# A selective scan and a routed dense layer in one kernel: the order of work inside a block changed, with other staging buffers and a tail whose tiles are loaded ahead

### What is the reference?

```python
xc = conv1d(einsum('ed,bld->bel', in_proj_w, ctx), conv_w) + conv_b     # 4 taps
u = silu(xc)                                                            # 1024 channels x 1024
x_dbl = einsum('ke,bel->bkl', x_proj_w, u)                              # 32 rows dt, 16 rows B, 16 rows C
delta = softplus(einsum('er,brl->bel', dt_proj_w, x_dbl[:, :32]) + dt_proj_b)
state = state * exp(delta * A[n]) + (delta * u) * B[n]                  # along l, for n = 0..15
y = sum_n state[n] * C[n] + D * u
x = x + swap(y * silu(layernorm(x)))
x = x + layernorm(x) @ W_base.T + b_base + top2_experts(layernorm(x))   # 8 experts of rank 8
```

### Which lines change?

- TensorE's order in a section: the next state's spread, then all other work, and `add_up` of the product last (before: spread, `add_up`, then the rest). All four matmuls of a front half are issued in one section instead of two in each of two. The dense chain begins one section later, and its eight products for the first output half come in pairs in four sections.
- State 8's drive moves from GpSimd to VectorE in the 12 blocks that have at most one front half: blocks 6, 14, 22, 23 and 24 to 31.
- The pieces of `u` for the reduction are loaded into the context buffer `ctx`, eight at a time, and the next context comes one block later.
- Start: the first `u` tiles are built in four `decay` buffers instead of two of `conv`; the gate's silu stands behind the first tiles; two projections run before the first reduction; the three-way split of B for the spreads is done by VectorE, and GpSimd no longer splits there; the first step size goes from PSUM through one softplus.
- Tail: the eight tiles behind the first have `x` and `yy` places of their own (`ctx` and `c_rows`; `b_rows` and `drive_rows`). They are all loaded without waiting for a tile before them, and the residual is added in place.

The diff, cut to its core (`half`, counts and indices that only follow from it are left out):

```diff
+B_ROWS = (1, 3, 6, 8, 11, 14)
+ON_POOL = [tuple(n for n in B_ROWS if n != 8 or len(HALVES[E]) > 1) for E in range(NBLK)]
 ...
+SPREAD = tuple(n for n in range(DS) if n not in ON_POOL[NBLK - 1])
 ...
+        def x1_place(j):
+
+            if j <= FIRST_TAIL:
+                return x1[:, j % 2, :]
+            return ctx[:, j - FIRST_TAIL - 1, :] if j <= FIRST_TAIL + NK else c_rows[:, j - FIRST_TAIL - 1 - NK, :]
+
+        def yy_place(j):
+
+            if j <= FIRST_TAIL:
+                return xn[:, :]
+            k = j - FIRST_TAIL - 1
+            return b_rows[:, k, :] if k < len(B_ROWS) else drive_rows[:, k - len(B_ROWS), :]
 ...
             def load_ctx(b, k):
 
-                after(sp, x_ready if b > 1 else x0_ready, 0 if b == 0 else NE if b == 1 else HALF_INDEX[b * NE - 1, 1] + 1)
+                if b == 1:
+                    sp.wait_ge(x0_ready, NE)
+                elif b > 1:
+                    sp.wait_ge(us_used, (b - 1) * 2 * NE)
 ...
-                sp.dma_start(u_rows[U], conv[:, U % 2, :]).then_inc(u_out[U % 2], 16)
+                sp.dma_start(u_rows[U], decay[:, U % DECAYS, :] if U < NE else conv[:, U % 2, :]).then_inc(u_out[U % 2], 16)
 ...
-                after(sp, us_used, (b - 1) * 2 * NE + s - 3)
+                    sp.wait_ge(x_ready, HALF_INDEX[b * NE + NE - 1, 1] + 1)
+                after(sp, us_used, (b - 1) * 2 * NE + s - NE + 1)
                 h, c = s // NE, s % NE
-                sp.dma_start(conv[:, s % 4 // 2, half(s % 2)], u_rows[b * NE + c][:, half(h)]).then_inc(us_in[s % 4], 16)
+                sp.dma_start(ctx[:, c // 2, half(c % 2)], u_rows[b * NE + c][:, half(h)]).then_inc(us_in[c], 16)
 ...
-                after(sp, x1_ready, 2 * j)
-                if j > FIRST_TAIL + 1:
-                    sp.wait_ge(res_ready, 2 * j - 2)
-                else:
+                if j <= FIRST_TAIL:
+                    after(sp, x1_ready, 2 * j)
                     for h in range(2):
                         after(sp, res_out[h], 16 * (j - 1))
-                sp.dma_start(x1[:, j % 2, :], x_rows[j]).then_inc(x_in, 16)
+                elif j <= FIRST_TAIL + NK:
+                    sp.wait_ge(us_used, (B - 1) * 2 * NE)
+                else:
+                    sp.wait_ge(prod_ready, NBLK * DS)
+                sp.dma_start(x1_place(j), x_rows[j]).then_inc(x_in if j <= FIRST_TAIL else x_tail[j - FIRST_TAIL - 1], 16)
 ...
-                    sp.wait_ge(x1_ready, 2 * j)
-                sp.dma_start((xn if j <= FIRST_TAIL else yy_tail)[:, :], yy_tiles[j]).then_inc(yyt_in, 16)
+                sp.dma_start(yy_place(j), yy_tiles[j]).then_inc(yyt_in if j <= FIRST_TAIL else yy_tail[j - FIRST_TAIL - 1], 16)
 ...
                 if r == NE - 2 and b + 1 < B:
-                    if m == 2:
-                        for s in range(4):
+                    if m == 0:
+                        for s in range(NE):
                             load_us(b + 1, s)
-                    if 6 <= m <= 9:
-                        for s in range(4 + 2 * (m - 6), 6 + 2 * (m - 6)):
+                    if m in (6, 7, 8):
+                        for s in range(NE + 3 * (m - 6), min(NE + 3 * (m - 6) + 3, 2 * NE)):
                             load_us(b + 1, s)
-                    if m in (13, 14):
-                        for s in range(12 + 2 * (m - 13), 14 + 2 * (m - 13)):
-                            load_us(b + 1, s)
-                    if m == 3 and b + 2 < B:
-                        for k in range(NK):
-                            load_ctx(b + 2, k)
+                if r == NE - 1 and m == 0 and b + 2 < B:
+                    for k in range(NK):
+                        load_ctx(b + 2, k)
+                if E == NBLK - 1 and m == 6:
+                    for j in range(FIRST_TAIL + 1, FIRST_TAIL + 1 + NK):
+                        load_x(j)
 ...
-            load_x(FIRST_TAIL + 1)
-            load_yy(FIRST_TAIL + 1, NBLK)
+            for j in range(FIRST_TAIL + 1, NT):
+                load_yy(j, NBLK)
+                if j > FIRST_TAIL + NK:
+                    load_x(j)
             for j in range(FIRST_TAIL, NT):
                 store_half(j, 0)
                 store_half(j, 1)
-                if j + 2 < NT:
-                    load_x(j + 2)
-                    load_yy(j + 2, NBLK)
 ...
-                    last = nc.tensor.matmul(bank_b[:, :], w_x[:, c, :], conv[:, s % 4 // 2, half(s % 2)], start=(c == 0), stop=(c == NE - 1))
+                    pe.wait_ge(us_in[c], 16 * (2 * (b - 1) + h + 1))
+                    last = nc.tensor.matmul(bank_b[:, :], w_x[:, c, :], ctx[:, c // 2, half(c % 2)], start=(c == 0), stop=(c == NE - 1))
 ...
+            def reduce_first(c):
+
                 pe.wait_ge(u_ready, c + 1)
                 for h in range(2):
-                    last = nc.tensor.matmul(y_ps[:, half(h)], w_x[:, c, :], conv[:, c % 2, half(h)], start=(c == 0), stop=(c == NE - 1),
+                    last = nc.tensor.matmul(y_ps[:, half(h)], w_x[:, c, :], decay[:, c % DECAYS, half(h)], start=(c == 0), stop=(c == NE - 1),
                                             skip_group_check=True)
                 last.then_inc(u_used, 1)
+
+            project_first(0)
+            project_first(1)
+            pe.wait_ge(w_x_in, 16)
+            for c in range(2, NE):
+                project_first(c)
+                reduce_first(c - 2)
+            reduce_first(NE - 2)
+            reduce_first(NE - 1)
             pe.wait_ge(w_bdt_in, 16)
-            dt_half(0, 0)
-            dt_half(0, 1)
+            for h in range(2):
+                pe.wait_ge(xd_copied, h + 1)
+                nc.tensor.matmul(row[0][:, half(h)], w_bdt[96:96 + DR, 0:P], xd[96:96 + DR, half(h)], start=True, stop=True).then_inc(dt_ready, 1)
             pe.wait_ge(ident_in, 16)
             pe.wait_ge(sel_in, 16)
+            pe.wait_ge(delta_ready, 1)
             spread(0, 0)
 
             def section(E, m):
                 b, r, j = E // NE, E % NE, E - LATE
                 q, dense = E * DS + m, E >= LATE
-                if (m + 1) % DS in ON_DVE and q + 1 < NBLK * DS:
+                if ((q + 1) // DS, (q + 1) % DS) in D_INDEX:
                     spread((q + 1) // DS, (q + 1) % DS)
+
+                if m < 2 and E + 1 < NBLK:
+                    dt_half(E + 1, m)
+                if m in (2, 4):
+                    turn_gate(E, m // 2 - 1)
+
+                if dense and m in (2, 3):
+                    turn(j, m - 2, beside, True)
+                if dense and m == 4:
+                    if j == 0:
+                        pe.wait_ge(dense_in, 32)
+                    route(j, beside)
+
+                if m in (5, 8) and len(HALVES[E]) > (m - 5) // 3:
+                    project(E, (m - 5) // 3, range(NK))
+                if r == NE - 2 and b + 1 < B and 5 <= m <= 7:
+                    reduce_u(b + 1, 0, range(3 * (m - 5), min(3 * (m - 5) + 3, NE)))
+
+                if dense:
+                    if m in (6, 7, 9, 10):
+                        k = 2 * (6, 7, 9, 10).index(m)
+                        product(j, 0, [k, k + 1], beside, True)
+                    if m == 11:
+                        turn_gates(j, beside, True)
+                    if m == 12:
+                        experts(j, 0, beside)
+                if m == 12 and len(HALVES[E]) > 2:
+                    project(E, 2, range(NK))
+                if r == NE - 2 and b + 1 < B and 12 <= m <= 14:
+                    reduce_u(b + 1, 1, range(3 * (m - 12), min(3 * (m - 12) + 3, NE)))
+                if dense:
+                    if m >= 13:
+                        product(j, 1, range(3 * (m - 13), min(3 * (m - 13) + 3, NE)), beside, True)
+                    if m == 15:
+                        experts(j, 1, beside)
+
                 if q >= 2:
                     add_up(q - 2)
                 if m == 6:
                     add_skip(E)
-
-                if m < 2 and E + 1 < NBLK:
-                    dt_half(E + 1, m)
-                if m in (2, 4):
-                    turn_gate(E, m // 2 - 1)
-
-                if dense and m in (1, 2):
-                    turn(j, m - 1, beside, True)
-                if dense and m == 3:
-                    if j == 0:
-                        pe.wait_ge(dense_in, 32)
-                    route(j, beside)
-
-                for i, at in enumerate((5, 8, 12)):
-                    if len(HALVES[E]) > i and m in (at, at + 1):
-                        project(E, i, range(2 * (m - at), 2 * (m - at) + 2))
-                if r == NE - 2 and b + 1 < B and 5 <= m <= 8:
-                    reduce_u(b + 1, 0, range(2 * (m - 5), 2 * (m - 5) + 2))
-
-                if dense:
-                    if 4 <= m <= 9:
-                        product(j, 0, [m - 4], beside, True)
-                    if m == 10:
-                        product(j, 0, [6, 7], beside, True)
-                    if m == 11:
-                        turn_gates(j, beside, True)
-                    if m == 12:
```

(113 more changed lines are left out.)

146 lines of the change are left out of this document (74 added, 72 removed).

### What does the profiler show before the change?

The page is one execution under the profiler, slowest core; times in us unless marked ns, Lnnn a source line. Parts: engine busy times, 40 slices in busy tenths (PEclk is TensorE's granted clock), DMA queues, the critical chain, the costliest instruction groups (busy, mean ns, idle before and its releaser), DMA issues.

```text
span 2299.4 us, 23586 instructions
## 1 busy us (share of the span) xinstructions
PE 1871.5 (81%) x7968; PEld 1125.1 (49%) x7968; DVE 1768.0 (77%) x1412; ACT 1267.3 (55%) x1707; POOL 1804.4 (78%) x812
## 2 busy tenths in 40 slices
PE   8677777766778888888988888888888788778888
PEld 3244444444455455555554555555555455454444
DVE  3388888878898888877888898888989999992101
ACT  3455555545566656546566665556666666643222
POOL 0288888889988888889988888899999999993010
PEclk9777777769779998889889998899999999999998
DMA  4655455575655555676655555676766655652121
GB/s 140 228 220 185 157 190 176 189 255 198 237 184 180 194 199 181 208 270 217 227 174 192 199 194 194 203 255 213 250 205 205 210 202 203 209 191 71 62 71 46
DMA packets 157977, 435.85 MB, mean 190 GB/s; under 512 B 14528, under 2 KB 47552, under 8 KB 157728
## 3 DMA queue, kind: packets, MB, share of 16 engines
q1 hardware_dynamic: 157856, 434.34, 55.4%
HBM read 383.43 MB, written 50.86 MB: 189 GB/s over the span
## 4 chain that ended last, share of the span: by engine, by line
PE 37%; DVE 26%; issue 13%; POOL 13%; ACT 6%; DMA 5%; SPq 0%; DVEq 0%; POOLq 0%; ACTq 0%
DVE state L993 17%; POOL prod L1121 8%; PE y_ps L460 8%; PE bank_b L412 8%; PE bank_a L514 7%; DVE row L980 5%; DVE conv L972 3%; PE row L454 3%; POOL drive_rows L1114 2%; PE bank_b L514 2%; PE row L536 2%; DMA decay<-yy_d 2%; PE bank_a L525 2%; POOL x L1129 1%; DMA conv<-u_d 1%
## 5 line engine op out<-in xcount | busy, mean ns | idle before, releaser
L1121 POOL TENSOR_TENSOR prod<-state,c_rows 128x1024 f32<-128x1024 f32 x512 | 1200.5, 2357 | 198.9 <-DVE state L993 162.1
L993 DVE TENSOR_TENSOR_SCAN state<-decay,row 128x1024 f32<-128x1024 f32 x320 | 730.6, 2283 | 5.2
L460 PE MATMUL y_ps<-ident,prod 128*128 128x128 f32 x4096 | 628.0, 304 | 125.9 <-POOL prod L1121 120.5
L460 PEld LDWEIGHTS y_ps<-ident,prod 128*128 128x128 f32 x4096 | 542.1, 157 | 338.9 <-POOL prod L1121 220.6
L980 DVE TENSOR_TENSOR row<-du,row 128x1024 f32<-128x1024 f32 x320 | 388.2, 1213 | 103.3 <-PE row L454 72.4
L1114 POOL TENSOR_TENSOR drive_rows<-du,b_rows 128x1024 f32<-128x1024 f32 x192 | 453.8, 2364 | 0.1
L993 DVE TENSOR_TENSOR_SCAN state<-row,drive_rows 128x1024 f32<-128x1024 f32 x192 | 435.5, 2268 | 21.2 <-POOL drive_rows L1114 15.0
L514 PE MATMUL bank_a<-w_o,xnT 128*128 128x512 f32 x816 | 395.4, 601 | 1.3 <-DVE x L1044 1.3
L454 PE MATMUL row<-parts,sel 96*128 96x512 bf16 x640 | 221.5, 432 | 205.1 <-DVE state L993 194.7
L750 ACT ACTIVATE decay<-delta,a 128x1024 f32<-128x1024 f32 x320 | 359.8, 1135 | 0.1
L750 ACT ACTIVATE row<-delta,a 128x1024 f32<-128x1024 f32 x192 | 214.2, 1116 | 243.8 <-DVE state L993 242.9
(11 more groups left out here) (103 smaller groups left out, 1730.8 us busy)
## 6 DMA issues: line engine op xcount, KB each, us to landing
c_rows<-bc_d SPq DMA_DIRECT2D x512, 512.0 KB, 4.1
xrow<-in_x SPq DMA_DIRECT2D x32, 512.0 KB, 7.1
u_d<-conv SPq DMA_DIRECT2D x32, 512.0 KB, 5.4
skip<-u_d SPq DMA_DIRECT2D x32, 512.0 KB, 6.0
yy_d<-yy SPq DMA_DIRECT2D x32, 512.0 KB, 6.3
x<-in_x SPq DMA_DIRECT2D x32, 512.0 KB, 6.8
b_rows<-bc_d SPq DMA_DIRECT2D x24, 512.0 KB, 5.4
conv<-u_d SPq DMA_DIRECT2D x48, 256.0 KB, 5.5
```

Of the source, the lines that this page charges most:

```text
L460: last = nc.tensor.matmul(y_ps[:, i * P:(i + 1) * P], source[:, i * P:(i + 1) * P], ident[:, :], start=(first and i % (H // P) == 0), stop ...
L993: nc.vector.tensor_tensor_scan(state[:, q % STATES, :], factor, term, 0.0, ALU.mult, ALU.add).then_inc(scan_done, 1)
L1121: nc.gpsimd.tensor_tensor(prod[:, q % PRODS, :], state[:, q % STATES, :], c_rows[:, q % RING, :], ALU.mult).then_inc(prod_ready, 1)
```

### How fast was the old version?

| What | Value |
|---|---|
| Median of 3 runs | 2297.03 us (2294.46 to 2306.67) |
| The profiled execution, its own time | 2301.22 us |
| Its span | 2299.4 us |
| TensorE busy | 1871.5 us (81%) |
| VectorE busy | 1768.0 us (77%) |
| GpSimd busy | 1804.4 us (78%) |
| ScalarE busy | 1267.3 us (55%) |
| Mean granted TensorE clock | 0.879 |

### Did it help?

Run time went down by 5.0%.

The changed kernel takes 2187.07 us (median of 4 runs, 2181.77 to 2192.58) against 2301.85 us of the kernel before (4 runs): a ratio of 0.950, 95% interval 0.946 to 0.955. It is 115 us faster. The profiled execution has a span of 2187.2 us against 2299.4.

A forecast was written before the change was run, and what follows sets the result against it. Bound by stretch: GpSimd in the last eight blocks, the chain between engines in earlier blocks, TensorE busy 171.61 of 200 us in the tail. Terms: 2297 - 95 = 2202, put a little higher at 2208 us, range 2165 to 2258.

The forecast's parts named there:

- The term for the start: Start: an earlier first convolution and two GpSimd splits of 2.1 us leaving the path to the first scan, -13 us.
- the tail's: Tail: all tiles loaded ahead end the late loads that delay ScalarE's gates and leave TensorE standing 28.4 us; -30 us.
- that for the last eight blocks: Last eight blocks: a 2.36 us drive per block leaves GpSimd, 1.5 us counted as VectorE gets near full; -12 us.
- The largest: Blocks 0 to 22: a burst brings projected halves a section earlier, net of sums holding GpSimd's product buffer longer; -34 us.
- a higher clock: Tail: the clock, 0.91 there, should rise a little once the wait goes; included in the tail's -30 us.
- the staging: Blocks reducing u: staging eight pieces of u at once takes some 2 us off each of three blocks, -6 us.
- strongest way to the other side: Late sums hold GpSimd's product and the scan about 4.5 us in 23 blocks, ending about 2335 us; slower by over 0.5%: 0.06.
- a guess of 1.5 us gained a block: Blocks 0 to 22: of 8.7 us GpSimd idles per block, 1.5 us counted as gained, giving the -34 us.

### Why was the prediction right, and where only its sum was?

The prediction was 2208 us with a range of 2165 to 2258; the kernel took 2187 us, 115 us less than before. The direction and the range held. The term for the start was right, the tail's was too small, that for the last eight blocks too large. The largest, a gain of 34 us for projected halves that come in one burst, net of the sum behind them, failed: in the changed kernel this pair of edits costs 13 us. That blocks 0 to 22 came out near the forecast all the same is luck: the dense chain's new place, which the forecast put at nothing, brought over 40 us.

**The start, forecast -13 us, measured -13.7.** The first scan begins at 92.4 us instead of 106.2. Both reasons given stand in the trace. The first convolution starts at 15.6 us instead of 18.2, as it no longer waits behind the gate's rows, and the last projection of the start ends at 72.1 us instead of 78.1. From there to the first scan it is 20.3 us instead of 28.1: GpSimd begins `du` (the step size times `u`) at 88.8 us, where before it began at 102.5, right behind the two splits of B. No run took the two apart.

**The tail, forecast -30 us, measured -44.** The mechanism held and the size was off. The wait was named as a load that starts too late, which makes ScalarE deliver the gates late, so that TensorE stands. A run in which each load waited again for GpSimd's add of the tile before left the tail at 179.1 us; a run that put the loads back behind the stores of the tile two before, in the one DMA queue, made it 213.0 us. So what held the loads was their place behind these stores in the queue, which issues in the order of its list. With the loads behind the stores TensorE again stood 21.2 us for the gates. In the kernel before, that queue stood for the residual of each tile (`prod` is the residual's place), and GpSimd for the load:

```profile
SPq L294 <- DVE prod L1044: 194.6, 18, 14.2
```

The term was too small because TensorE's own work became shorter too. The forecast counted the 28.4 us in which TensorE waits for the gates, and under 2 us for a higher clock. The two tails, before and after:

```profile
core 0: us, PE busy (x) PEld busy (x) DVE busy (x) ACT busy (x) POOL busy (x), PEclk, DMA share, GB/s
2079.00:2299.00 220.00, 188.03 (x580) 97.59 (x577) 25.64 (x101) 55.69 (x126) 23.12 (x18) 0.92 0.19 64
...
2010.00:2187.00 177.00, 170.53 (x582) 89.13 (x580) 26.17 (x102) 54.83 (x126) 24.32 (x18) 1.00 0.18 67
```

TensorE's idle time falls from 32.0 to 6.5 us, about what was counted, and its busy time for the same matmuls falls from 188.0 to 170.5 us, with a granted clock of 1.00 instead of 0.92. The tile period went from 24.2 to 18.2 us. In the tail the changed kernel's chain of waits is TensorE work one after the other; here are the longest pieces of one tile and the start of the next (start, duration):

```profile
2040.68 6.87 PE bank_a L524 x16
2047.65 2.58 PE bank_b L524 x6
2051.97 2.58 PE bank_b L524 x6
2056.28 1.76 PE bank_b L524 x4
2058.91 6.87 PE bank_a L524 x16
```

From 2040.68 to 2058.91 is 18.23 us. In the chain of waits before the change the first six matmuls into `bank_b` of a tile take 2.77 to 4.27 us instead of 2.58, in all tiles but the last. The Trainium skill, "TensorE: Matmul & The Clock Gate", "What's actually happening", says that the throttled clock is the default and that activity releases it; by that rule a tail without gaps is also a tail at full clock, and the trace agrees, with 1.00 against 0.92.

**The last eight blocks, forecast -12 us for the drive that leaves GpSimd, measured -1.3 (440.5 to 439.2 us).** This term was too large. It allowed for a VectorE that gets near full, and counted 1.5 of the 2.36 us saved per block. Part of the gain exists: in the four kernels with the sum directly behind the spread these blocks take 431.1 to 433.3 us, 7 to 9 us less than before, or about 1 us a block. With the sum last the same blocks take 432.2 to 439.2 us in four kernels that differ only elsewhere, so the late sum, which the forecast put at nothing here, takes between nothing and most of it, and one execution of each cannot say which. With the drive put back on GpSimd they take 446.1 us, and the kernel 5.5 us more in all, which is no more than the scatter of its runs.

**Blocks 0 to 22, forecast -40 us (-34 for the bursts net of the late sum, -6 for the staging), measured -51.** The sum is near, the parts are not. A half is half a tile of the next batch's `u`, four matmuls on TensorE, then the start of a convolution on ScalarE, then the taps on VectorE. The sum is TensorE's adding up of GpSimd's products; the spread is TensorE's laying out of a row of B, from which VectorE makes the next drive. With the halves in two sections and the sum directly behind the spread, both as before, the kernel takes 2173.8 us, so the burst and the late sum together cost 13 us where 34 us of gain were counted. This is the step that failed. The parts can be read one by one:

- Bursts: with the sum directly behind the spread, issuing the halves in two sections again takes 61 us more. ScalarE waits 230.6 us for halves without bursts and 112.7 us with them, and VectorE's taps wait 52.5 us for ScalarE without and 2.8 us with.
- The dense chain one section later, its products in pairs: putting it back takes 41 us more with bursts and 43 us more without, with the sum directly behind the spread; 35 of the 41 lie in blocks 8 to 22. The prediction gave it nothing; it is a term left out. In blocks 23 to 31, which have no front halves, it moves 1 us. A piece of the chain of waits of the kernel before (L412 is the projection, L514 the dense product, L460 the sum) shows a half with both in between:

```profile
1274.16 1.98 PE bank_b L412 x4
1276.14 0.86 PE bank_a L514 x2
1277.44 1.75 PE y_ps L460 x16
1279.19 1.73 PE bank_b L412 x4
1280.94 0.79 ACT conv L697
```

Some 3.7 us of projection took 6.8 us to get to ScalarE. With a burst nothing stands inside a half, and the dense chain's place still counts 41 us: ScalarE's wait for halves rises only from 112.7 to 131.3 us with the old place, and GpSimd's idle time before the product from 97.2 to 136.3 us, 96.0 of it for the scan. What holds the scan there, and which part of the dense edit counts, the section or the pairs, was not tried.

- Staging: the three blocks with the reduction take 21 us less in all with only staging, start, tail and state 8 changed, against 6 forecast for staging. State 8's drive moves in the same three blocks. With the sum last, moving it back made them 0.3, 1.9 and 1.5 us shorter, so it is hardly what gains there, but with the sum early this was not run. In the changed kernel itself blocks 14 and 22 take 68.2 and 68.1 us, since the reduction too stands ahead of the late sum, where they take 63.9 and 61.5 with the sum early and the bursts kept.
- The late sum: it costs 74 us (2187.1 against 2112.9 us), of which 64 us lie in blocks 0 to 22, 2.8 us a block, and some 10 in the rest. The prediction had the mechanism, both in the term and as its strongest way to the other side, where late sums hold GpSimd's product for 4.5 us a block and the time ends at about 2335 us (its own terms come to about 2340). In the forecast itself the cost was swallowed by a guess of 1.5 us gained a block.

**The main cause of the outcome**, then, is the order of TensorE's work inside a block, together with the tail's loads. Step by step in medians: with only the staging, the start, the tail and state 8's drive changed the kernel takes 2217.0 us against 2295.5 before, 78.5 less. The traces of these two kernels lie 87 us apart: 46 are the tail, whose loads no longer stand in the DMA queue behind the stores, 13 the start, and 27 the blocks (21 in the three with the reduction, 10 in the last nine, and 4 lost elsewhere). The dense chain one section later brings 43 us more (2173.8), the halves in one burst 61 us more (2112.9), and the sum placed last gives 74 us of that back (2187.1). The steps add up to 108 us; the other 6 of the 115 are the kernel before, whose median was 2301.85 us beside the changed kernel and 2295.5 beside these runs. The fastest kernel measured is not the changed one but the one with the sum left in its old place, at 2112.9 us.

How the late sum costs: GpSimd has two product buffers, so product q needs the sum of product q - 2. In the changed kernel the four matmuls of a burst and what else is due stand ahead of that sum. A piece of the changed kernel's chain of waits, in block 18 (start, duration, instructions; L421 is the projection, L470 the sum, L464 the spread, L1010 VectorE's drive):

```profile
1224.84 3.70 PE bank_b L421 x8
1228.54 0.87 PE y_ps L470 x8
1229.42 0.45 PE row L464 x2
1229.89 1.23 DVE row L1010
```

The burst takes 3.70 us, the sum comes behind it, and only then the next spread, for which VectorE waits. So one burst holds both: GpSimd's next product through the sum, and VectorE's next drive through the spread. "Spread first" only puts the spread ahead of the work of its own section; a full section in front of it delays it all the same. With the sum early the sum is out of the burst's way and only the spread is behind it: VectorE's wait for spreads is 74.6 us instead of 115.2, GpSimd's idle time before the product 97.2 instead of 171.6. With the halves in two sections the late sum costs only 4.5 us, though GpSimd waits 101.7 us for the sum there too. The late sum has a good side as well: the projections no longer stand behind it. Without bursts it brings ScalarE's wait for halves down from 230.6 to 163.0 us, which nearly pays for what it costs GpSimd. With bursts the halves come in time already (112.7 us with the early sum, 122.1 with the late one), and the cost is left alone. The waits show this; the two sides were not priced apart.

The Trainium skill, "Perfetto Trace Analysis", "Tensor Engine Instruction (MATMUL, LD_WEIGHTS)", calls VectorE, ScalarE and GpSimd strictly first in, first out. The trace agrees: in the piece of blocks before the change above ScalarE stands for 6.33 us, starts the convolution (L697) at 1280.94 us, and starts the next decay, which stands behind it in its list, only at 1281.62 us.

### What carries over to other kernels?

Two edits of an order can each bring next to nothing or even cost a little alone, and be worth 65 us together: price a burst together with what stands behind it, by asking which release (a buffer freed for another engine) it delays. On an engine that works in order, put what frees another engine's buffer ahead of long work that nobody waits for yet. When a load is late, look first at what its DMA queue stands for: with places of their own but loads issued behind the stores, 34 of the tail's 44 us were gone. And when a sum of terms comes out right, check the terms one by one: here the largest had the wrong sign.

### What did the runs show of the hardware that was not expected?

The granted clock rose further than counted once TensorE had hardly any gaps in the tail: 1.00 with 139.10 of 140 us busy, from 0.91 with 171.61 of 200, and 0.93 again, with 139.74 of 160, with the loads back behind the stores. In the blocks it moved with the order as well, from 0.91 to 0.97 in blocks 17 to 20, which the changed kernel passes in 237 us instead of 255, though TensorE's busy share there hardly moved (221.37 of 255 us before, 203.38 of 237 after):

```profile
1192.00:1447.00 255.00, 221.37 (x992) 137.58 (x990) 223.63 (x185) 158.61 (x216) 222.22 (x101) 0.91 0.58 194
...
1147.00:1384.00 237.00, 203.38 (x987) 129.04 (x986) 224.07 (x186) 157.64 (x216) 222.74 (x100) 0.97 0.63 209
```

What of the blocks' gain is owed to the clock alone was not separated.
